# Normalised rows written once, and two products with the identity per tile in place of one transpose

## The chip, the cores and the metric

The kernel runs on one core of one Trainium2 chip. The metric is the device time of one execution in microseconds. Three runs of the kernel before took 489.95, 488.07 and 490.42 us; their median is 489.95.

## What is computed

Two images of 1024 tokens of 64 numbers pass through a linear attention with a given decay matrix; 128 text tokens are embedded and appended, so that 2 x 1152 tokens of 64 numbers are left. Then four steps follow, each of which adds its output to its input `h`, and each of which first normalises every token:

```python
def _layernorm(x, axis=-1, eps=1e-05):
    m = jnp.mean(x, axis=axis, keepdims=True)
    v = jnp.var(x, axis=axis, keepdims=True)
    return (x - m) / jnp.sqrt(v + eps)
...
h = h + _L0_attn_ref(_layernorm(h, axis=-1), ...)   # softmax over the queries, masked
h = h + _L0_ffn_ref(_layernorm(h, axis=-1), ...)    # two routed layers of 128, relu
h = h + _L1_attn_ref(_layernorm(h, axis=-1), ...)   # 8 heads, sigmoid weights
h = h + _L1_ffn_ref(_layernorm(h, axis=-1), ...)    # 8 experts, top 2, gelu
```

The last step also adds the normalised tokens themselves, since its experts' output is added to its input. Everything is fp32.

## The kernel before

The 2304 tokens lie as 18 tiles of 128 tokens, nine for each image, tokens on partitions and 64 numbers along the row. The order of the work on each engine is written out by hand, with semaphores between them. Stage "a" is the decay attention, "c" the first softmax attention, "d" the routed layers, "e" the attention with 8 heads and "f" the mixture of experts. Stages e and f are interleaved: 216 steps of scores (L862) and weighted values (L881), 36 steps to a chunk of 384 tokens, with the mixture of the chunk before between them.

A norm is made in parts (`NORM_PARTS`): two of 9 tiles for c and for d, parts of 9, 6 and 3 tiles for e, and six of 3 tiles for f. `norm_step` runs on VectorE: the sum (L379), the centred rows `xc` (L382), their squares (L386, or ScalarE at L405), the sum of squares (L389) and the variance (L391). GpSimd raises it to the power -1/2 (L332). Then VectorE multiplies and writes the normalised rows (L398). `xs` holds each tile's row twice side by side, 128 numbers to a token; `x2` is the same memory seen as tile, copy and number.

TensorE transposes such a tile of 128 by 128 with one call (L434 in `transpose_group` for c, d and e, L898 in `chunk_transposes` for f). The result in PSUM holds the transposed tile of 64 numbers by 128 tokens in partitions 0 to 63 and once more in 64 to 127. ScalarE or VectorE copies it to `x_t` (L446, L1268) or `xf` (L1296). The two copies are there because the products that follow use the array in quarters of 64 by 64: the upper rows of partitions feed one pair of quarters, the lower the other.

In time order the transposes stand so on TensorE: for c the first 9 tiles ahead of the last decay product (L575), and 4, 4 and 1 tiles between the first steps of c (L734); for d 9 tiles ahead of the last product of c (L749), then 8 and 1 after chunks 5 and 6 of the routed layers (L810); for e 9 tiles after the last output of d (L939), and 8 and 1 among the first steps (L959 to L962); for f 3 tiles in step 9 of each of the five chunks (L979) and 3 in the tail (L1039). On GpSimd, `d_bias_out` (L341) adds a bias to `h` behind each power for d, and L363 reads the normalised rows for the final sum of f.

Of the kernel before, what the change touches and what calls it, by code (L numbers as in the profile page):

```python
# [27 lines left out]
P = 128  # L28
B = 2
D = 64  # L30
# [64 lines left out]
def program(nc, x_stack, w_stack, w_plain, w_factors, w_late, gamma_t, w_br, w_poly, ids, turns, route, w_route, out):  # L95
    with ExitStack() as ctx:
        def sb(name, shape, dt=F32):
            return ctx.enter_context(nc.sbuf_tensor(name, shape, dt))
# [3 lines left out]
        def s(name):  # L102
            if name not in sems:
                sems[name] = ctx.enter_context(nc.semaphore(name))
            return sems[name]


        raw1 = sb("raw1", [P, 2048])
        xs = sb("xs", [P, NT * P])
        x_t = sb("x_t", [P, TOK])  # L110
        raw2 = sb("raw2", [P, NT * D + PAIRS * D + LAYERS * GROUPS])
        plain = sb("plain", [P, NK])
# [70 lines left out]
        res = mid[:, 3 * TOK:4 * TOK]  # L183
        wr = big[:, :].rearrange("p (g l n) -> p g l n", g=GROUPS, l=LAYERS)

        x2 = xs[:, :].rearrange("p (t r d) -> p t r d", r=2, d=D)
        wm = raw1[:, 0:HEADS * D]
        wv = raw1[:, HEADS * D:2 * HEADS * D]
        v_all = mid[:, :].rearrange("p (t n) -> p t n", n=HEADS * D)
# [129 lines left out]
        @block.gpsimd  # L319
        def _(pool):  # L320
            pool.memset(stat[:, 3, :], -0.5).then_inc(s("expo"), 1)
            pool.memset(powers_d, 0.0).then_inc(s("powers_zero"), 1)
            pool.memset(base_e, math.e).then_inc(s("base_e"), 1)
            pool.wait_ge(s("ids_in"), 16)
            for b in range(B):
                pool.indirect_dma_start(tok4[:, 0, b * TURNS:(b + 1) * TURNS], None, turns,
                                        bass.IndirectOffsetOnAxis(ap=idx[:, b:b + 1], axis=0)).then_inc(s("turns_in"), 16)

            def rstd(st, b):
                t = tiles_of(st, b)  # L330
                pool.wait_ge(s(st + "_var"), b + 1)
                pool.tensor_tensor(stat[:, 2, t], stat[:, 1, t], stat[:, 3, t], ALU.pow).then_inc(s(st + "_rstd"), 1)  # L332

            pool.wait_ge(s("expo"), 1)
            for b in range(B):
                rstd("c", b)

            def d_bias_out(b):
                t = slice(b * J, (b + 1) * J)
                pool.wait_ge(s("norm_xc"), nth("d", b))  # L340
                pool.tensor_tensor(h[:, t, :], h[:, t, :], plain[:, K_BOD:K_BOD + D].unsqueeze(1).broadcast_to([P, J, D]),  # L341
                                   ALU.add).then_inc(s("d_hb"), 1)

            pool.wait_ge(s("plain_rest_in"), 16)
            for l in range(LAYERS):
                ws = plain[:, K_WS + l * HID:K_WS + (l + 1) * HID]
                pool.tensor_tensor(ws, ws, ident, ALU.add).then_inc(s("ws_id"), 1)
            for b in range(B):
                rstd("d", b)
                d_bias_out(b)  # L350
            for n in range(3):
                rstd("e", n)

            for f in range(K):
                t = tiles_of("f", f)
                rstd("f", f)

                pool.wait_ge(s("f_xn"), f + 1)
                for i in range(KT):
                    if f:  # L360
                        pool.wait_ge(s("h5"), KT * (f - 1) + i + 1)
                    n = t.start + i
                    pool.tensor_tensor(parts[i][:, ME, :], h[:, n, :], x2[:, n, 0, :], ALU.add).then_inc(s("f_hx"), 1)  # L363

                if f == K - 1:
                    continue
                pool.wait_ge(s("f_logits"), f + 1)
                pool.tensor_tensor(gate[1][:, t, :], base_e.unsqueeze(2).broadcast_to([P, KT, ME]), gate[0][:, t, :],  # L368
                                   ALU.pow).then_inc(s("f_exp"), 1)


        def norm_step(dve, st, b, i):
# [19 lines left out]
            if i == 4:  # L392
                dve.wait_ge(s(st + "_rstd"), b + 1)
                if st == "d":
                    dve.wait_ge(s("c_tr"), 3 * (b + 1))
                if st == "e":
                    dve.wait_ge(s("d_tr"), 3 if b == 0 else 6)
                dve.tensor_tensor(x2[:, t, :, :], xc[:, t, :].unsqueeze(2).broadcast_to([P, n_t, 2, D]),  # L398
                                  stat[:, 2, t].unsqueeze(2).unsqueeze(3).broadcast_to([P, n_t, 2, D]), ALU.mult).then_inc(s(st + "_xn"), 1)

        def norm_act(act, b):

# [25 lines left out]
        def transpose_group(pe, st, n):  # L428
            t0, k = tr_tiles(st, n)
            before = [m for m in range(n) if tr_bank(st, m) == tr_bank(st, n)]  # L430
            if before:
                pe.wait_ge(s(st + "_xt"), before[-1] + 1)
            for i in range(k):
                m = pe.transpose(bank(tr_bank(st, n), i * P, (i + 1) * P), xs[:, (t0 + i) * P:(t0 + i + 1) * P], ident)  # L434
            m.then_inc(s(st + "_tr"), 1)

        def transposes_pe(pe, st, b):
# [40 lines left out]
        def _(pe):  # L478
# [416 lines left out]
            def chunk_transposes(f, bk):  # L895
                pe.wait_ge(s("f_xn"), f + 1)
                for i in range(KT):
                    m = pe.transpose(bank(bk, i * P, (i + 1) * P), xs[:, (f * KT + i) * P:(f * KT + i + 1) * P], ident)  # L898
                m.then_inc(s("f_tr"), 1)

            def router(f, bk):
# [752 lines left out]
```

## Time and profile before

| | us |
|---|---|
| median of three runs | 489.95 |
| the profiled execution | 488.15 |
| its span in the profile | 486.0 |
| TensorE busy | 447.4 |
| VectorE busy | 202.5 |
| ScalarE busy | 245.3 |
| GpSimd busy | 49.6 |

A stretch's times are us from the start of the span. PE is TensorE's products, PEld its weight loads, DVE VectorE, ACT ScalarE, POOL GpSimd. In a row of PE, "128*64" is the number of active rows and columns of the array, and "128x64" behind it partitions and streamed columns. "L434" is line 434 of the kernel. A bracket at a row's end is the idle time of the engine before it, and what ended it. The durations of single products overlap: each begins before the one ahead has drained, so a group's rate is read from its whole length and count. PEclk is the granted clock of TensorE, 1.00 for 2.4 GHz and 0.50 for 1.2 GHz.

### The profile page before, as it was taken

The numbers are of one execution on the slowest core, as the hardware profiler recorded it, in microseconds if no ns is written. First come the engines' busy times: TensorE is split into PE (matmuls) and PEld (weight loads), VectorE is DVE, ScalarE is ACT, GpSimd is POOL, SyncE is SP. The second block draws the span as 40 slices with busy tenths as digits, with TensorE's granted clock in tenths as the row PEclk, the third lists the DMA queues.
The fourth block names the chain that finished last, engine by engine and source line by source line (L and its number), as shares of the span: only waits on it lengthen the run. The fifth ranks groups of instructions, "written<-read, shape, count | busy, mean of one in ns | idle before, by whom it ended". The sixth has DMA issues, their size and how long they took to land.

```text
span 486.0 us, 16283 instructions
## 1 busy us (share of the span) xinstructions
PE 447.4 (92%) x7230; PEld 279.0 (57%) x7230; DVE 202.5 (42%) x418; ACT 245.3 (50%) x357; POOL 49.6 (10%) x49
## 2 busy tenths in 40 slices
PE   5999697797969999999999999999999999999962
PEld 2445475675845555646765676556654766567632
DVE  3676856853664322123242306122612233231556
ACT  2223453433235555656656575557565665566540
POOL 2001300201110000013001300031001300130010
PEclk9999899999969999999999999999999999999996
DMA  7933333300010000000000000000000000000000
GB/s 275 319 109 104 105 101 101 101 14 1 3 48 1 3 1 1 2 3 1 1 11 1 1 4 9 3 1 1 3 9 2 3 1 11 2 1 1 11 1 9
DMA packets 14725, 16.84 MB, mean 35 GB/s; under 512 B 4098, under 2 KB 12866, under 8 KB 14658
## 3 DMA queue, kind: packets, MB, share of 16 engines
q1 hardware_dynamic: 14594, 15.82, 10.4%
q8 instruction: 57, 0.93, 0.8%
q14 instruction: 10, 0.08, 0.1%
q0 software_dynamic: 64, 0.00, 0.0%
HBM read 15.22 MB, written 0.59 MB: 33 GB/s over the span
## 4 chain that ended last, share of the span: by engine, by line
PE 77%; issue 9%; DVE 8%; POOL 2%; ACT 2%; DMA 1%; ACTq 0%; SPq 0%; DVEq 0%; POOLq 0%
PE ps L862 26%; PE ps L881 25%; PE ps L535 3%; PE ps L519 2%; PE ps L670 2%; PE ps L834 2%; PE ps L717 2%; PE ps L434 2%; PE ps L825 2%; PE ps L788 2%; PE ps L931 1%; POOL stat L332 1%; PE ps L918 1%; DVE small L1189 1%; DVE xs L398 1%
## 5 line engine op out<-in xcount | busy, mean ns | idle before, releaser
L1540 ACT ACTIVATE big<-ps 128x768 f32<-128x768 f32 x216 | 175.0, 811 | 120.8 <-PE ps L862 119.5
L862 PE MATMUL ps<-big,x_t 64*64 64x384 f32 x1728 | 187.0, 485 | 0.2 <-DVE mid L1262 0.2
L881 PE MATMUL ps<-big,mid 64*64 64x384 f32 x1728 | 185.7, 482 | 0.0
L881 PEld LDWEIGHTS ps<-big,mid 64*64 64x64 f32 x1728 | 82.2, 133 | 57.1 <-issue 22.4
L862 PEld LDWEIGHTS ps<-big,x_t 64*64 64x64 f32 x1728 | 76.8, 133 | 41.9 <-issue 13.7
L332 POOL TENSOR_TENSOR stat<-stat 128x3 f32<-128x3 f32 (+2 forms) x13 | 16.3, 1256 | 383.0 <-DVE stat L391 383.0
L1256 DVE COPY big<-ps 128x384 f32<-128x384 f32 x24 | 13.4, 557 | 93.2 <-PE ps L825 93.2
L1499 ACT ACTIVATE mid<-ps,small 128x1152 f32<-128x1152 f32 (+7 forms) x18 | 16.0, 890 | 20.5 <-DVE small L1189 18.3
L368 POOL TENSOR_TENSOR big<-small,big 128x24 f32<-128x24 f32 x5 | 20.8, 4165 | 28.4 <-DVE big L1315 28.4
L670 PE MATMUL ps<-front,x_t 64*64 64x512 f32 (+6 forms) x160 | 17.2, 495 | 6.0 <-ACT mid L1499 5.3
L1079 DVE TENSOR_TENSOR front<-ps,mid 128x1024 f32<-128x1024 f32 x16 | 19.5, 1221 | 6.3 <-PE ps L519 6.3
L717 PE MATMUL ps<-mid 64*64 64x64 f32 x816 | 18.7, 225 | 3.5 <-DVE mid L1170 1.7
L1369 DVE TENSOR_REDUCE raw<-big 128x64 f32<-128x576 f32 x18 | 20.8, 1154 | 0.6
L717 PEld LDWEIGHTS ps<-mid 64*64 64x64 f32 x816 | 17.6, 137 | 6.0 <-issue 3.4
L1353 DVE TENSOR_TENSOR big<-ps,big 128x512 f32<-128x512 f32 x18 | 12.4, 690 | 17.7 <-PE ps L931 17.7
L788 PEld LDWEIGHTS ps<-mid,big 128*64 128x64 f32 x512 | 18.0, 138 | 2.8
L535 PE MATMUL ps<-front,big 64*64 64x512 f32 x128 | 18.3, 599 | 1.4 <-DVE front L1079 1.4
L1189 DVE TENSOR_REDUCE small<-ps 128x1 f32<-128x1152 f32 (+7 forms) x18 | 16.9, 936 | 5.3 <-PE ps L676 4.4
L398 DVE TENSOR_TENSOR xs<-tmp,stat 128x384 f32<-128x384 f32 (+2 forms) x13 | 14.2, 1097 | 9.6 <-POOL stat L332 9.6
L519 PE MATMUL ps<-front 64*64 64x512 f32 x128 | 17.7, 590 | 0.4 <-DVE front L1059 0.4
L1262 DVE COPY mid<-ps 128x512 f32<-128x512 f32 x13 | 9.0, 690 | 21.9 <-PE ps L834 21.9
L931 PEld LDWEIGHTS ps<-raw,big 64*64 64x64 f32 x576 | 14.0, 148 | 7.1 <-ACT big L1553 3.5
(155 smaller groups left out, 401.1 us busy)
## 6 DMA issues: line engine op xcount, KB each, us to landing
big<-w_route SPq DMA_DIRECT2D x64, 128.0 KB, 2.1
mid<-gamma_t SPq DMA_DIRECT2D x8, 512.0 KB, 7.4
big<-w_factors SPq DMA_DIRECT2D x1, 576.0 KB, 11.3
out<-raw SPq DMA_DIRECT2D x6, 96.0 KB, 1.8
front<-x_stack SPq DMA_DIRECT2D x2, 256.0 KB, 3.8
big<-w_stack SPq DMA_DIRECT2D x1, 292.0 KB, 2.9
plain<-w_plain SPq DMA_DIRECT2D x1, 288.0 KB, 10.3
big<-w_late SPq DMA_DIRECT2D x1, 256.0 KB, 3.1
```

Source lines behind the costliest of these rows:

```text
L332: pool.tensor_tensor(stat[:, 2, t], stat[:, 1, t], stat[:, 3, t], ALU.pow).then_inc(s(st + "_rstd"), 1)
L368: pool.tensor_tensor(gate[1][:, t, :], base_e.unsqueeze(2).broadcast_to([P, KT, ME]), gate[0][:, t, :], ALU.pow).then_inc(s("f_exp"), 1)
L519: m = pe.matmul(ps[k * D:(k + 1) * D, o:o + BANK], ka[r * D:(r + 1) * D, b, j * P + k * D:j * P + (k + 1) * D], qa[r * D:(r + 1) * D, b, : ...
L535: m = pe.matmul(ps[k * D:(k + 1) * D, o:o + BANK], va[r * D:(r + 1) * D, b, j, :], pa[n % RA][r * D:(r + 1) * D, k * BANK:(k + 1) * BANK], ...
L670: pe.matmul(ps[k * D:(k + 1) * D, o + c0:o + c1], x, gc[b][r * D:(r + 1) * D, c0:c1], start=True, stop=False, skip_group_check=True)
L717: m = pe.matmul(ps[k * D:(k + 1) * D, o:o + D], pc[n % RC][r * D:(r + 1) * D, q * P + k * D:q * P + (k + 1) * D], vs[n % RC][r * D:(r + 1) ...
L788: m = pe.matmul(ps[k * D:(k + 1) * D, d0 + g * GT:d0 + (g + 1) * GT], wr[:, c * DG + g, l, k * D:(k + 1) * D], hid[l][:, o + g * GT:o + (g ...
L862: m = pe.matmul(ps[k * D:(k + 1) * D, o:o + CH], x, g_ring[u % GR][hd * D:(hd + 1) * D, :], start=True, stop=True)
L881: m = pe.matmul(ps[hd * D:(hd + 1) * D, o:o + CH], v, pe_ring[r * D:(r + 1) * D, n % RING, hd, :], start=first, stop=last, skip_group_chec ...
L1189: dve.reduce_max(small[:, n % 2:n % 2 + 1], ps[:, o:o + w], AX_X, negate=True).then_inc(s("c_max"), 1)
L1369: dve.reduce_sum(h[:, n, :], parts[i].rearrange("p e d -> p d e"), AX_X).then_inc(s("h5"), 1)
L1540: act.activation(pe_ring[:, n % RING, :, :], ps[:, o:o + 2 * BANK].rearrange("p (h t) -> p h t", h=2)[:, :, 0:CH], ACT.Tanh, scale=0.5 * f ...
```

## The change

`xs` with its 18 x 128 columns becomes `xn` with 18 x 64, and the view `x2` goes. VectorE writes every normalised row once (L398). GpSimd's L363 reads it there. In `transpose_group` and `chunk_transposes` each call of `transpose` on 128 columns becomes two calls of `matmul`: the tile's 64 columns are the stationary operand, the identity of 128 columns streams, and the first product writes PSUM partitions 0 to 63, the second 64 to 127 of the same columns. Waits, semaphores, banks, groups and order are as before.

```diff
--- before.py
+++ after.py
@@ -106,7 +106,7 @@
 
 
         raw1 = sb("raw1", [P, 2048])
-        xs = sb("xs", [P, NT * P])
+        xn = sb("xn", [P, NT, D])
         x_t = sb("x_t", [P, TOK])
         raw2 = sb("raw2", [P, NT * D + PAIRS * D + LAYERS * GROUPS])
         plain = sb("plain", [P, NK])
@@ -183,7 +183,6 @@
         res = mid[:, 3 * TOK:4 * TOK]
         wr = big[:, :].rearrange("p (g l n) -> p g l n", g=GROUPS, l=LAYERS)
 
-        x2 = xs[:, :].rearrange("p (t r d) -> p t r d", r=2, d=D)
         wm = raw1[:, 0:HEADS * D]
         wv = raw1[:, HEADS * D:2 * HEADS * D]
         v_all = mid[:, :].rearrange("p (t n) -> p t n", n=HEADS * D)
@@ -360,7 +359,7 @@
                     if f:
                         pool.wait_ge(s("h5"), KT * (f - 1) + i + 1)
                     n = t.start + i
-                    pool.tensor_tensor(parts[i][:, ME, :], h[:, n, :], x2[:, n, 0, :], ALU.add).then_inc(s("f_hx"), 1)
+                    pool.tensor_tensor(parts[i][:, ME, :], h[:, n, :], xn[:, n, :], ALU.add).then_inc(s("f_hx"), 1)
 
                 if f == K - 1:
                     continue
@@ -395,8 +394,7 @@
                     dve.wait_ge(s("c_tr"), 3 * (b + 1))
                 if st == "e":
                     dve.wait_ge(s("d_tr"), 3 if b == 0 else 6)
-                dve.tensor_tensor(x2[:, t, :, :], xc[:, t, :].unsqueeze(2).broadcast_to([P, n_t, 2, D]),
-                                  stat[:, 2, t].unsqueeze(2).unsqueeze(3).broadcast_to([P, n_t, 2, D]), ALU.mult).then_inc(s(st + "_xn"), 1)
+                dve.tensor_tensor(xn[:, t, :], xc[:, t, :], stat[:, 2, t].unsqueeze(2).broadcast_to([P, n_t, D]), ALU.mult).then_inc(s(st + "_xn"), 1)
 
         def norm_act(act, b):
 
@@ -431,7 +429,9 @@
             if before:
                 pe.wait_ge(s(st + "_xt"), before[-1] + 1)
             for i in range(k):
-                m = pe.transpose(bank(tr_bank(st, n), i * P, (i + 1) * P), xs[:, (t0 + i) * P:(t0 + i + 1) * P], ident)
+                for r in range(2):
+                    o = tr_bank(st, n) * BANK + i * P
+                    m = pe.matmul(ps[r * D:(r + 1) * D, o:o + P], xn[:, t0 + i, :], ident, start=True, stop=True)
             m.then_inc(s(st + "_tr"), 1)
 
         def transposes_pe(pe, st, b):
@@ -895,7 +895,9 @@
             def chunk_transposes(f, bk):
                 pe.wait_ge(s("f_xn"), f + 1)
                 for i in range(KT):
-                    m = pe.transpose(bank(bk, i * P, (i + 1) * P), xs[:, (f * KT + i) * P:(f * KT + i + 1) * P], ident)
+                    for r in range(2):
+                        o = bk * BANK + i * P
+                        m = pe.matmul(ps[r * D:(r + 1) * D, o:o + P], xn[:, f * KT + i, :], ident, start=True, stop=True)
                 m.then_inc(s("f_tr"), 1)
 
             def router(f, bk):
```

## Rows read from the trace of the kernel before

**Rows 1.** The page, section 1: busy us, share of the span, instructions.

```profile
PE 447.4 (92%) x7230; PEld 279.0 (57%) x7230; DVE 202.5 (42%) x418; ACT 245.3 (50%) x357; POOL 49.6 (10%) x49
```

**Rows 2.** Stretch: us, busy PE, PEld, DVE, ACT, POOL, granted clock, DMA share, GB/s.

```profile
60.60:66.60 6.00, 6.00 (x181) 4.71 (x180) 3.31 (x9) 3.96 (x8) 0.00 (x0) 1.00 0.34 96
...
92.00:95.60 3.60, 1.46 (x52) 1.24 (x52) 3.07 (x3) 0.04 (x2) 1.85 (x2) 1.00 0.39 111
95.60:99.00 3.40, 3.04 (x41) 2.69 (x41) 1.44 (x7) 1.80 (x5) 0.00 (x0) 0.50 0.28 80
...
99.00:100.00 1.00, 1.00 (x45) 0.78 (x48) 0.00 (x0) 0.75 (x2) 0.00 (x0) 0.98 0.00 0
...
136.70:146.70 10.00, 7.24 (x61) 5.28 (x65) 6.48 (x14) 4.00 (x7) 2.17 (x2) 0.50 0.17 56
...
153.00:157.00 4.00, 4.00 (x45) 1.92 (x41) 1.58 (x3) 1.62 (x2) 0.00 (x0) 1.00 0.00 0
...
200.00:252.07 52.07, 52.07 (x753) 33.16 (x749) 16.44 (x40) 31.65 (x41) 5.89 (x5) 1.00 0.02 4
```

**Rows 3.** Groups by line and shape: busy us, mean ns, idle before.

```profile
L434 PE MATMUL ps<-plain,xs 128*128 128x128 f32 x54 | 10.3, 333 | 5.0 <-DVE raw L1227 3.3 <-DVE xs L398 1.4 <-ACT x_t L446 0.2
...
L386 DVE TENSOR_TENSOR tmp<-tmp 128x192 f32<-128x192 f32 x7 | 2.5, 357 | 0.2
...
L386 DVE TENSOR_TENSOR tmp<-tmp 128x576 f32<-128x576 f32 x3 | 2.2, 749 | 0.0
```

**Rows 4.** The order in time on PE, transposes at the upper clock.

```profile
42.65 1.09 PE L434 MATMUL ps<-plain,xs 128*128 128x128 f32 x8
...
60.61 0.66 PE L434 MATMUL ps<-plain,xs 128*128 128x128 f32 x4
```

**Rows 5.** The order in time on PE, and one piece of the chain of waits.

```profile
102.49 0.71 PE L784 MATMUL ps<-mid,plain 128*64 128x288 f32 x4 [1.06 <-ACT mid L1512]
103.00 1.11 PE L788 MATMUL ps<-mid,big 128*64 128x36 f32 x32
...
121.89 1.07 PE ps L799 x36
```

**Rows 6.** The order in time, PE and ACT, first transposes.

```profile
43.34 1.27 ACT L446 COPY x_t<-ps 128x512 f32<-128x512 f32 x3 [0.82 <-PE ps L434]
...
43.98 0.33 PE L434 MATMUL ps<-plain,xs 128*128 128x128 f32 x1 [0.24 <-ACT x_t L446]
44.24 0.66 PE L535 MATMUL ps<-front,big 64*64 64x512 f32 x4
```

**Rows 7.** The order in time, before the second block, by engine.

```profile
92.53 2.55 DVE L398 TENSOR_TENSOR xs<-tmp,stat 128x1152 f32<-128x1152 f32 x1 [0.97 <-POOL stat L332]
...
95.95 1.14 PE L717 MATMUL ps<-mid 64*64 64x64 f32 x32 [1.68 <-DVE mid L1170]
```

**Rows 8.** The order in time, second norm of the second block.

```profile
109.93 1.41 POOL L341 TENSOR_TENSOR raw<-raw,plain 128x576 f32<-128x576 f32 x1
109.99 2.55 DVE L398 TENSOR_TENSOR xs<-tmp,stat 128x1152 f32<-128x1152 f32 x1 [1.14 <-POOL stat L332]
...
112.60 1.09 PE L434 MATMUL ps<-plain,xs 128*128 128x128 f32 x8 [1.41 <-DVE xs L398]
```

**Rows 9.** The order in time, first norm of the last attention.

```profile
131.90 1.36 DVE L398 TENSOR_TENSOR xs<-tmp,stat 128x1152 f32<-128x1152 f32 x1 [1.37 <-POOL stat L332]
...
138.73 2.15 PE L434 MATMUL ps<-plain,xs 128*128 128x128 f32 x9 [3.31 <-DVE raw L1227]
...
141.61 0.92 PE L825 MATMUL ps<-x_t,raw 64*64 64x192 f32 x8 [0.72 <-ACT x_t L446]
```

**Rows 10.** The order in time, last chunk.

```profile
468.37 0.56 DVE L398 TENSOR_TENSOR xs<-tmp,stat 128x384 f32<-128x384 f32 x1 [0.96 <-POOL stat L332]
...
468.99 0.55 PE L898 MATMUL ps<-plain,xs 128*128 128x128 f32 x3 [0.36 <-DVE xs L398]
```

**Rows 11.** Group by line and shape, a transpose call of 64 columns.

```profile
L597 PE MATMUL ps<-plain,big 128*64 128x128 f32 x2 | 0.4, 286 | 0.0
```

## The prediction

> **What bounds the kernel now.** Read the page's busy shares first: TensorE is busy for 447.4 of 486.0 us, and no other engine for more than 245.3 [rows 1]. Then the busy time by stretch: in a whole chunk of the last stage TensorE is busy for all 52.07 us, VectorE for 16.4 and ScalarE for 31.7; TensorE is also full in the two stretches 60.6 to 66.6 and 153 to 157, where transposes of the first and of the last attention stand [rows 2]. So what lengthens TensorE's list there lengthens the kernel one for one, and what shortens VectorE there is worth nothing. It is otherwise around four norms: before two of them VectorE's write of the normalised rows holds up everything [rows 7, 8], before a third it is on the chain too [rows 9], and the last is in the tail [rows 10].
>
> **The price of one tile on TensorE.** Before, a tile of 128 tokens is one instruction, as L434 has 54 [rows 3] and L898 has 3 in each of six chunks [rows 10], for 72 tiles. Four of them take 0.66 us and eight take 1.09 [rows 4]: four more cost 0.43, so 0.11 us a tile at 2.4 GHz. At 1.2 GHz it is twice that, 0.21; nine take 2.15 us there with the first one's start and the last one's end [rows 9].
> After, a tile is two products, each with 128 rows, 64 active columns and 128 streamed columns. An fp32 product here is two instructions: L799 is 9 tiles by 2 halves and has 36 [rows 5]. The trace has no product of this width, so I bound it by neighbours. L799's 36 instructions of 64 streamed columns take 1.07 us, 0.119 us for the four that serve both halves of one tile. L784's four of 288 columns take 0.51 us (from 102.49 until L788 starts at 103.00) [rows 5]. A transpose streams 128 columns in 0.108 us, 0.84 ns each; four instructions of 288 columns one after the other at that rate would take 0.97 us. So the two column halves run side by side. For 128 columns a line between the two neighbours gives 0.119 + 64/224 x 0.39 = 0.23 us, and two passes at the transposes' rate give 0.22. I take 0.22: **+0.11 us a tile at the upper clock, +0.21 at the lower** (ends +0.10 and +0.13).
>
> **The saving on VectorE.** The write of 9 tiles is 1152 elements a partition and takes 1.36 us alone [rows 9]; a product of two SBUF operands over 576 elements takes 0.75 [rows 3]. So −0.61 us. For 3 tiles it is 0.56 [rows 10] against 0.36 for 192 elements [rows 3]: −0.20 us. Where GpSimd's bias add starts just before it, the 9-tile write takes 2.55 us [rows 7, 8] and ends 1.2 us after GpSimd's end [rows 8], the time of 1152 elements. It looks as if VectorE stands still while GpSimd's add runs and only then streams, so halving the elements saves the same 0.6 and not half of 2.55.
>
> **Site by site**, in order of time.
> - First norm of the first attention (42.65 us): the first copy to x_t starts at 43.34 [rows 6], when four transposes have landed, and the ninth waits for it until 43.98. New: four tiles end at about 43.80, the copy at 44.38, the eighth tile is issued by 44.45, so the wait vanishes; the ninth ends its issue at 44.7 and the next product starts there instead of at 44.24. +0.45. VectorE's shorter write is hidden: TensorE waited for a ScalarE copy.
> - Second half of that norm, 4 + 4 + 1 tiles (from 60.61): TensorE is busy without a hole [rows 2]. 9 x 0.11 = +1.0. VectorE's saving is hidden by the same full TensorE.
> - First norm of the second block (92.5 us): the write runs 92.53 to 95.07, and VectorE's next reduction, an exponential and TensorE's products at 95.95 follow it [rows 7]. −0.6. Then come 9 tiles at the lower clock: the stretch 95.6 to 99.0 stands at 0.50 [rows 2]. If that low stretch ends where it ended, 2.6 us are left for tiles that start at 96.4: six tiles of 0.43 fit, and three at 0.22 follow, ending at 99.65 against 99.16. Net +0.5 (+1.3 if all nine stay low).
> - Its second norm (110 us): TensorE waits 1.41 us for the write [rows 8]; −0.6, then 8 tiles, +0.88; the ninth is hidden by ScalarE's queue. Net +0.3.
> - First norm of the last attention (131.9): the write holds back two sums of VectorE that lead to the output product and so to the transposes at 138.73 [rows 9]. −0.6. Then 9 tiles at the lower clock. Four end near 140.1, eight near 141.8, and the last copy and the first product behind it (L825) come 1.1 us later than its 141.61. The products behind run at the lower clock until about 146.7 [rows 2]; what a delay pushes past that end runs twice as fast, so half comes back: +0.55.
> - Late tiles of the last attention (153.5): full TensorE. 9 x 0.11 = +1.0.
> - Five chunks of the mixture, 15 tiles, full TensorE [rows 2]: 15 x 0.11 = +1.65.
> - The last chunk: +0.33 on TensorE, −0.2 on VectorE, both in the chain [rows 10]: +0.1.
> GpSimd's reads of the rows change their stride and nothing else: 0, covered by their place behind the write and ahead of a sum much later. No wait is added and none is removed, so no queue gets a new holder.
> Sum: 0.45 + 1.0 + 0.5 + 0.3 + 0.55 + 1.0 + 1.65 + 0.1 = **+5.5 us**. The profiled execution took 488.15 us (486.0 of span and 2.15 around it), which gives 493.7. It lies 1.8 below the median of the runs shown, 489.95; on the median it is 495.5. The two runs near 488 and the two near 490 differ by about what one more low stretch of the clock costs (half of 3.4 us), so both kinds are to be expected of the new kernel too, and I give the number on the median.
>
> **Rivals.**
> - *The clock turns kinder.* From 92.0 until the fall at 95.6 TensorE was busy for 1.46 of 3.60 us; with the write 0.6 us shorter the hole is shorter, while the idle 1.41 us at 111.2 was followed by no fall [rows 2, 8]. Without the fall the second block's first norm gives −0.6 for the write, −0.5 for the products before the tiles and about 0 for nine tiles at 0.22 against 0.21: −1.1 in place of +0.5. Alternatively the low stretch from 136.7 ends sooner, since TensorE now has 3.8 us of solid work there in place of 1.95: a piece of it as long as that from 95.6 to 99.0, run at twice the speed, gives −1.7. Either gives 493.8 to 493.9, both 492.2. Against it: the low stretch of 95.6 to 99.0, filled for two thirds by transposes, was followed by the upper level as it was [rows 2]. The Trainium skill's page "TensorE: Matmul & The Clock Gate", section Part 4: PE-mode transpose, says that work in transpose mode does not count as busy for the clock in the same way. By that rule products would lift the clock earlier than transposes, which is this rival; the rise at 99.0 speaks against it. Chance 0.22.
> - *The clock turns worse*, or the low stretches grow with the work: +1.3 and +1.1 in place of +0.5 and +0.55, and one more stretch of 1.7: 497 to 499. Chance 0.10.
> - *Not slower.* If an identity product were issued as a single pass, both halves side by side would cost 0.11 us a tile, as before, and only VectorE's savings stay: −0.6 three times and −0.2, 488 on the median. For it: a 128x64 block at L597 is transposed with one instruction [rows 11]. Against it: L597 is a transpose call, every plain product has two instructions. It decides from where a tile costs under 0.03 us more than now: without the savings the sum is 7.5 us, 68 times 0.11, against 2.0 saved. The Trainium skill's page "TensorEngine Tiling (Array Packing)", section Restrictions, says that column tiling switches fp32 transpose mode off; no row here shows such a pair. Chance 0.06.
> - *The halves run one after the other.* Then a tile costs 0.44 us, +0.33: three times the 7.5 us less the 2.0 saved, so +20: 510. The side-by-side rows speak against it. Chance 0.02.
>
> **How the numbers follow.** Forecast, with the clock as it is: 0.60, 494.3 to 496.7. The cases above take the other 0.40. The range leaves out 510, 488 and the corner in which both clock gains come: 492.3 to 499. A measurement of this kernel can tell about 0.5% (2.45 us) from no change. Faster needs the single-pass case and more: 0.03. Within 0.5% are the rest of that case and half of the kinder clock (a gain of 2.2 to 3.9 us on the forecast): 0.12. Slower: 0.85.
>
> **What would show it.** Four instructions a tile (216 for L434's tiles and 72 for L898's); a pitch near 0.11 us from pair to pair; the write at about 1.95 us at the two norms with GpSimd's add and 0.75 alone; the chunk at 52.07 + 3 x 0.11 = 52.4 us; the ninth tile at 42.65 without its wait. A chunk that does not grow would show that TensorE had room; a chunk that grows by 1 us would show halves in series. I am wrong if the low stretches of the granted clock move by one or more.

## The result, and the profile after

| | before | changed |
|---|---|---|
| median, us | 489.01 (4 runs) | 496.31 (4 runs, 494.69 to 496.49) |
| ratio | | 1.014, 95% interval 1.010 to 1.018 |
| profiled execution, us | 488.15 | 494.69 |
| its span | 486.0 | 492.5 |

The changed kernel is slower, by 7.3 us of the medians and by 6.5 of the two profiled executions; the forecast was +5.5, 495.5 us, in a range of 492.3 to 499. Here and below the medians are of all runs, while ratios and intervals leave out runs more than 1.5% above the fastest of their kernel.

The page of the changed kernel, section 1 and the clock line of section 2 (before: [rows 1]; there TensorE had 7230 products):

```profile
PE 453.9 (92%) x7446; PEld 286.3 (58%) x7446; DVE 198.1 (40%) x418; ACT 245.4 (50%) x357; POOL 49.1 (10%) x49
...
PEclk9999899999989999999999999999999999999997
```

TensorE has 216 instructions more and is busy for 6.5 us more; VectorE has the same number and is busy for 4.4 less.

Groups by line and shape in the changed kernel, which answer to [rows 3] and to L597 in [rows 11]:

```profile
L434 PE MATMUL ps<-plain,xn 128*64 128x128 f32 x216 | 15.5, 297 | 4.1 <-DVE raw L1229 3.3 <-DVE xn L397 0.8
...
L397 DVE TENSOR_TENSOR xn<-tmp,stat 128x576 f32<-128x576 f32 x5 | 6.4, 1282 | 3.8 <-POOL stat L331 3.8
...
L900 PE MATMUL ps<-plain,xn 128*64 128x128 f32 x72 | 5.3, 281 | 0.2 <-DVE xn L397 0.2
L362 POOL TENSOR_TENSOR big<-raw,xn 128x64 f32<-128x64 f32 x18 | 5.2, 319 | 2.8 <-DVE xn L397 2.8
...
L397 DVE TENSOR_TENSOR xn<-tmp,stat 128x192 f32<-128x192 f32 x7 | 2.5, 358 | 5.8 <-POOL stat L331 5.8
```

Four instructions a tile, 216 for 54 tiles and 72 for 18. The small write takes 0.36 us.

The order in time on TensorE, changed kernel: the first transposes, which answer to [rows 6], then those of two successive chunks (the chunk before: [rows 2]):

```profile
43.45 2.22 PE L434 MATMUL ps<-plain,xn 128*64 128x128 f32 x36
45.59 1.09 PE L535 MATMUL ps<-front,big 64*64 64x512 f32 x8
...
223.66 0.88 PE L900 MATMUL ps<-plain,xn 128*64 128x128 f32 x12
...
276.05 0.77 PE L900 MATMUL ps<-plain,xn 128*64 128x128 f32 x10
```

The last row ends with the window that was asked for, so it counts 10 of the chunk's 12; it is likewise in the pairs of chunks below. Nine tiles stand in one piece, without the wait that the ninth had; the product behind them starts 2.14 us after the first tile in place of 1.59. The first tile itself starts at 43.45 in place of 42.65 [rows 4]: 0.80 us of the difference between the two profiles lie ahead of the first changed product, 0.7 of them in the first 8 us of the span. The chunk takes 52.39 us, from 223.66 to 276.05, in place of 52.07.

The norms of the second block in the changed kernel, in order of time by engine. They answer to [rows 7, 8], and to two products of the kernel before that stand behind the tiles there:

```profile
99.16 0.81 PE L717 MATMUL ps<-mid 64*64 64x64 f32 x40
...
113.62 0.71 PE L784 MATMUL ps<-mid,plain 128*64 128x288 f32 x4
```

The changed kernel:

```profile
96.43 1.41 POOL L340 TENSOR_TENSOR raw<-raw,plain 128x576 f32<-128x576 f32 x1
...
96.50 1.95 DVE L397 TENSOR_TENSOR xn<-tmp,stat 128x576 f32<-128x576 f32 x1 [0.97 <-POOL stat L331]
...
99.33 0.70 PE L717 MATMUL ps<-mid 64*64 64x64 f32 x32 [1.96 <-DVE mid L1172]
99.96 2.22 PE L434 MATMUL ps<-plain,xn 128*64 128x128 f32 x36
102.11 0.81 PE L717 MATMUL ps<-mid 64*64 64x64 f32 x40
...
112.95 1.95 DVE L397 TENSOR_TENSOR xn<-tmp,stat 128x576 f32<-128x576 f32 x1 [1.15 <-POOL stat L331]
...
114.95 1.97 PE L434 MATMUL ps<-plain,xn 128*64 128x128 f32 x32 [0.81 <-DVE xn L397]
116.75 0.66 PE L784 MATMUL ps<-mid,plain 128*64 128x288 f32 x4
```

The write takes 1.95 us at both, 0.6 less than before. At the first norm the products run at the upper clock: L717's 32 take 0.70 us in place of 1.14, and nine tiles of twice the work take about what nine took.

The first norm of the last attention in the changed kernel, which answers to [rows 9]:

```profile
136.59 0.76 DVE L397 TENSOR_TENSOR xn<-tmp,stat 128x576 f32<-128x576 f32 x1 [1.37 <-POOL stat L331]
...
142.82 3.68 PE L434 MATMUL ps<-plain,xn 128*64 128x128 f32 x36 [3.30 <-DVE raw L1229]
147.21 0.56 PE L825 MATMUL ps<-x_t,raw 64*64 64x192 f32 x8 [0.72 <-ACT x_t L446]
```

Stretches of the changed kernel with their clock (us, busy PE, PEld, DVE, ACT, POOL, granted clock, DMA share, GB/s):

```profile
57.40:63.80 6.40, 5.74 (x87) 4.10 (x91) 3.40 (x5) 1.71 (x4) 1.23 (x2) 0.50 0.34 102
...
99.20:103.00 3.80, 3.67 (x112) 3.31 (x116) 1.27 (x7) 2.33 (x7) 0.00 (x0) 1.00 0.16 41
...
122.30:125.30 3.00, 3.00 (x40) 2.42 (x38) 0.46 (x1) 0.32 (x2) 0.00 (x0) 0.50 0.02 5
...
142.70:145.80 3.10, 2.98 (x28) 3.01 (x30) 1.59 (x5) 0.59 (x1) 1.96 (x2) 0.50 0.58 181
```

All low stretches have moved or changed their length. Before there were three between 50 and 150 us, of 3.4, 3.4 and about 10 us (55, 96 and 137 us); now three of 6.8, 3.4 and 3.4 (57, 122 and 142). So the difference of two single profiles is the change plus a different course of the clock, and the experiments have to part the two.

### The profile page after: what moved, and what is told of

The parts are those of the page before. It is cut to its first block, busy times and chain, and to the rows that moved or that the text cites. A ratio compares the mean times of both kernels' runs of the same rounds, so it can differ in the third digit from the quotient of the medians.

```text
span 492.5 us, 16715 instructions
## 1 busy us (share of the span) xinstructions
PE 453.9 (92%) x7446; PEld 286.3 (58%) x7446; DVE 198.1 (40%) x418; ACT 245.4 (50%) x357; POOL 49.1 (10%) x49
## 4 chain that ended last, share of the span: by engine, by line
PE 77%; issue 9%; DVE 9%; POOL 2%; ACT 2%; DMA 1%; ACTq 0%; SPq 0%; DVEq 0%; POOLq 0%
PE ps L862 26%; PE ps L881 25%; PE ps L434 3%; PE ps L535 3%; PE ps L519 2%; PE ps L670 2%; PE ps L717 2%; PE ps L788 2%; PE ps L825 2%; PE ps L933 1%; POOL stat L331 1%; PE ps L834 1%; DVE small L1191 1%; PE ps L784 1%; PE ps L920 1%
## 5 line engine op out<-in xcount | busy, mean ns | idle before, releaser
L862 PE MATMUL ps<-big,x_t 64*64 64x384 f32 x1728 | 187.1, 485 | 0.3 <-DVE mid L1264 0.3
L862 PEld LDWEIGHTS ps<-big,x_t 64*64 64x64 f32 x1728 | 76.9, 133 | 42.0 <-issue 14.6
L1501 ACT ACTIVATE mid<-ps,small 128x1152 f32<-128x1152 f32 (+7 forms) x18 | 16.0, 890 | 19.2 <-DVE small L1191 17.1
L670 PE MATMUL ps<-front,x_t 64*64 64x512 f32 (+6 forms) x160 | 17.1, 488 | 6.9 <-ACT mid L1501 6.1
L717 PE MATMUL ps<-mid 64*64 64x64 f32 x816 | 18.9, 229 | 3.0 <-DVE mid L1172 2.0
L717 PEld LDWEIGHTS ps<-mid 64*64 64x64 f32 x816 | 17.9, 140 | 5.6 <-issue 2.8
L788 PEld LDWEIGHTS ps<-mid,big 128*64 128x64 f32 x512 | 19.0, 144 | 3.3 <-issue 0.9
L1355 DVE TENSOR_TENSOR big<-ps,big 128x512 f32<-128x512 f32 x18 | 12.4, 690 | 17.2 <-PE ps L933 17.2
L434 PE MATMUL ps<-plain,xn 128*64 128x128 f32 x216 | 15.5, 297 | 4.1 <-DVE raw L1229 3.3
L788 PE MATMUL ps<-mid,big 128*64 128x36 f32 x512 | 18.2, 229 | 0.0
L1521 ACT ACTIVATE mid<-mid 128x288 f32<-128x288 f32 x16 | 6.9, 443 | 21.6 <-DVE mid L1219 21.6
```

What stands on the lines that cost most here:

```text
L434: m = pe.matmul(ps[r * D:(r + 1) * D, o:o + P], xn[:, t0 + i, :], ident, start=True, stop=True)
L670: pe.matmul(ps[k * D:(k + 1) * D, o + c0:o + c1], x, gc[b][r * D:(r + 1) * D, c0:c1], start=True, stop=False, skip_group_check=True)
L717: m = pe.matmul(ps[k * D:(k + 1) * D, o:o + D], pc[n % RC][r * D:(r + 1) * D, q * P + k * D:q * P + (k + 1) * D], vs[n % RC][r * D:(r + 1) ...
L788: m = pe.matmul(ps[k * D:(k + 1) * D, d0 + g * GT:d0 + (g + 1) * GT], wr[:, c * DG + g, l, k * D:(k + 1) * D], hid[l][:, o + g * GT:o + (g ...
L862: m = pe.matmul(ps[k * D:(k + 1) * D, o:o + CH], x, g_ring[u % GR][hd * D:(hd + 1) * D, :], start=True, stop=True)
```

## The experiments

**The changed kernel again, and its two halves alone.** Three kernels, with a fourth below, ran beside the kernel before on one chip. The first is the changed kernel unaltered.

> The changed kernel once more, beside the partial ones, on the same chip. Theory A (a tile costs 0.11 us more at the upper clock and 0.21 at the lower, VectorE's shorter write gives 2.0 back on the path): 5.5 us over the kernel before, and 1 to 2 us more or less with where the low stretches of TensorE's clock fall, so 5 to 8. Rival B (the change also moves the clock for good, since products stand where transposes stood): a steady share of the difference would be in the length of the low stretches, and the mean granted clock of all its runs would lie on one side of the kernel before's.

Measured: 496.42 us median (495.58 to 496.89) against 488.68; ratio 1.014, interval 1.011 to 1.017. So the size of 7 to 8 us stands. The sign that rival B named for itself came too: the mean granted clock of the six runs is 0.969 to 0.971, and that of 21 of the 23 runs of the kernel before 0.973 or more. The profile of one of them (496.19 us) shows where:

```profile
56.30:63.10 6.80, 6.21 (x75) 3.83 (x73) 3.47 (x8) 2.41 (x4) 2.14 (x3) 0.50 0.39 111
121.20:127.90 6.70, 6.70 (x92) 5.28 (x92) 0.91 (x2) 1.19 (x3) 0.00 (x0) 0.50 0.01 2
141.70:148.40 6.70, 4.11 (x36) 3.74 (x36) 3.48 (x10) 1.41 (x4) 2.17 (x2) 0.50 0.29 86
```

These are three low stretches of 6.8 us, 20.5 us in all. The first profile of the kernel before has 17.1 us of them there and the first of the changed kernel 13.7. TensorE is busy in them, taken whole, for 17.2, 13.7 and 12.5 us. (The changed kernel's first profile is the fastest of its first four runs and has their highest mean granted clock, 0.981; two of the others have 0.971, as here.) Work at the lower clock takes twice as long, so half of that is what the clock costs: by this estimate 1.7 us more here than in the kernel before.

The second keeps VectorE's double write and takes the products; the same edit stands in `chunk_transposes`:

```diff
-                m = pe.transpose(bank(tr_bank(st, n), i * P, (i + 1) * P), xs[:, (t0 + i) * P:(t0 + i + 1) * P], ident)
+                for r in range(2):
+                    o = tr_bank(st, n) * BANK + i * P
+                    m = pe.matmul(ps[r * D:(r + 1) * D, o:o + P], x2[:, t0 + i, r, :], ident, start=True, stop=True)
...
```

> VectorE still writes each row twice side by side, TensorE makes the two copies by two products that read either copy. Theory A: 7.5 us over the kernel before, 2.0 over the changed kernel, since only the write's saving is missing. Rival C (the write was never on the path that decides, TensorE alone sets the time): the same as the changed kernel, within 0.5 us. The chunk of the last stage is 52.39 us as in the changed kernel by both.

Measured: 496.14 us median, ratio 1.015 (1.011 to 1.018). By the medians that is the same as the changed kernel, as rival C had it, and not 2.0 us over it. But its clock was higher: the mean granted clock of its six runs is 0.967 to 0.984, 0.975 in the middle, and its profile has 10.2 us of low stretches between 50 and 150 us in place of 20.5.

The third keeps the transposes and takes the single write. The second copy is left out: GpSimd sets it to zero once at the start, and TensorE's first transposes wait for that, so the output isn't the reference's:

```diff
...
-                dve.tensor_tensor(x2[:, t, :, :], xc[:, t, :].unsqueeze(2).broadcast_to([P, n_t, 2, D]),
-                                  stat[:, 2, t].unsqueeze(2).unsqueeze(3).broadcast_to([P, n_t, 2, D]), ALU.mult).then_inc(s(st + "_xn"), 1)
+                dve.tensor_tensor(x2[:, t, 0, :], xc[:, t, :], stat[:, 2, t].unsqueeze(2).broadcast_to([P, n_t, D]), ALU.mult).then_inc(s(st + "_xn"), 1)
...
```

> TensorE transposes 128 columns with one instruction as before; VectorE writes only the first copy, and the second is set to zero once by GpSimd at the start, so the lower copy of the transposed rows is zero and the output is not the reference's. Theory A: 2.0 us under the kernel before (0.6 at each of the two norms of the second block, 0.6 at the first norm of the last attention, 0.2 in the tail), the write takes 1.95, 1.95 and 0.75 us there. Rival C: no change. In the chunks of the last stage both expect 52.07 us as before.

Measured: 487.32 us median, ratio 0.996 (0.993 to 0.998): 1.4 us under the kernel before, where 2.0 were expected, so the write is on the path, against rival C. The medians of the second and the third kernel, +7.5 and −1.4, don't add up to the changed kernel's +7.7; the traces do, where both are at one clock. At the second norm of the second block, from the start of the write to the next product of the layer, all at the upper clock. First the kernel with the products alone, then the one with the single write alone (before: [rows 8], and L784 there at 113.62):

```profile
113.72 2.55 DVE L398 TENSOR_TENSOR xs<-tmp,stat 128x1152 f32<-128x1152 f32 x1 [1.14 <-POOL stat L332]
...
116.33 1.97 PE L436 MATMUL ps<-plain,xs 128*64 128x128 f32 x32 [1.41 <-DVE xs L398]
118.13 0.66 PE L786 MATMUL ps<-mid,plain 128*64 128x288 f32 x4
```

```profile
109.95 1.95 DVE L399 TENSOR_TENSOR xs<-tmp,stat 128x576 f32<-128x576 f32 x1 [1.14 <-POOL stat L333]
...
111.95 1.09 PE L434 MATMUL ps<-plain,xs 128*128 128x128 f32 x8 [0.81 <-DVE xs L399]
112.97 0.71 PE L785 MATMUL ps<-mid,plain 128*64 128x288 f32 x4
```

| from the write's start to that product, us | | against before |
|---|---|---|
| before | 113.62 − 109.99 = 3.63 | |
| products alone | 118.13 − 113.72 = 4.41 | +0.78 |
| single write alone | 112.97 − 109.95 = 3.02 | −0.61 |
| changed | 116.75 − 112.95 = 3.80 | +0.17 |

0.78 − 0.61 = 0.17: at this place the two halves add up to the hundredth. So both terms are real, and what covers the write's saving in whole runs is the clock: in the profile of the products alone TensorE is busy for 9.0 us in low stretches ahead of the tail, against 17.2 in the profile of 496.19 us, which by the same estimate is 4.1 us in its favour.

**The mixture alone.** The same edit as in the second kernel, in `chunk_transposes` only.

> Two products in place of a transpose only in the mixture's 18 tiles, 3 in each chunk; the rows are still written twice, all other transposes are as before. Theory A: the chunk goes from 52.07 to 52.39 us (three tiles of 0.11), five times, and 0.33 us in the tail: 2.0 us over the kernel before. If TensorE had room in the chunk, it stays at 52.07 and the difference is 0.3.

Measured: 491.64 us median, ratio 1.0045 (1.002 to 1.007), 1.0 to 3.4 us over the kernel before; the 2.0 of the sum lies inside. In its trace the chunk takes 273.25 − 220.85 = 52.40 us, as expected, and not 52.07.

**Halves apart, and products twice.** What sets the price of a tile? In the changed kernel's `chunk_transposes` the first edit turns the loops round, the second issues each product twice:

```diff
-                for i in range(KT):
-                    for r in range(2):
+                for r in range(2):
+                    for i in range(KT):
```

```diff
-                    for r in range(2):
+                    for r in range(4):
...
-                        m = pe.matmul(ps[r * D:(r + 1) * D, o:o + P], xn[:, f * KT + i, :], ident, start=True, stop=True)
+                        m = pe.matmul(ps[r % 2 * D:(r % 2 + 1) * D, o:o + P], xn[:, f * KT + i, :], ident, start=True, stop=True)
```

> The changed kernel, but in the mixture's three tiles all products for partitions 0 to 63 are issued first and all for 64 to 127 behind them. Same instructions, same columns, same bytes. Theory A (a tile costs 0.22 us and not 0.44 because neighbours in the list use the two column halves at the same time): the chunk goes from 52.39 to 53.05 us (3 tiles of 0.22 more), less by up to 0.2 if the last product of the first half and the first of the second overlap. Rival D (what sets the price is the number of instructions or weight loads): stays at 52.39.

> The changed kernel, but each of the mixture's products is issued twice into the same place, four products a tile in place of two. Theory A: a pair of products for both halves costs 0.22 us, so the chunk goes from 52.39 to 53.05 us. If TensorE had hidden room in the chunk: less than half of that.

Two successive chunks on TensorE, first with the halves apart, then with the products twice:

```profile
223.40 1.15 PE L900 MATMUL ps<-plain,xn 128*64 128x128 f32 x12
...
276.06 0.76 PE L900 MATMUL ps<-plain,xn 128*64 128x128 f32 x7
```

```profile
224.48 1.53 PE L900 MATMUL ps<-plain,xn 128*64 128x128 f32 x24
...
277.52 1.20 PE L900 MATMUL ps<-plain,xn 128*64 128x128 f32 x18
```

Twice the products make the chunk 277.52 − 224.48 = 53.04 us, 0.65 more than 52.39: 0.22 us a pair, and no hidden room. With the halves apart it is 52.66, 0.27 more and not 0.65. So the count of instructions alone doesn't set the price, since the count is unchanged. My picture that only neighbours overlap falls too: in this trace the first product for the upper half starts 0.28 us after the first for the lower, with three of the six instructions for the lower half still to come. The single executions took 496.06 and 499.40 us.

**GpSimd's bias add behind the write.** Why did the write take 2.55 us? In the kernel before, and in the changed one:

```diff
-                pool.wait_ge(s("norm_xc"), nth("d", b))
+                pool.wait_ge(s("d_xn"), b + 1)
```

> The kernel before, but GpSimd's bias add of the second block waits for VectorE's write of the normalised rows, in place of starting 0.06 us ahead of it. Theory A (VectorE's write stands still for GpSimd's add and only then streams): the write takes 1.36 in place of 2.55 us at both norms, the first moves everything behind it 1.2 us forward, the second 1.2: 2.4 us under the kernel before, plus or minus what the clock does. Rival E (the write is slow there for another reason, such as its own operands): it still takes 2.55 us and the time is unchanged.

> The changed kernel with the same move of GpSimd's bias add. Theory A: the write takes 0.75 in place of 1.95 us at both norms; 2 to 2.4 us under the changed kernel, still 4 to 5 over the kernel before. Rival E: 1.95 us as before, no change.

The write and the add at the first norm, first in the kernel before with the add moved, then in the changed one:

```profile
96.51 1.36 DVE L398 TENSOR_TENSOR xs<-tmp,stat 128x1152 f32<-128x1152 f32 x1 [0.97 <-POOL stat L332]
...
97.94 1.40 POOL L341 TENSOR_TENSOR raw<-raw,plain 128x576 f32<-128x576 f32 x1 [1.47 <-DVE xs L398]
```

```profile
95.35 0.76 DVE L397 TENSOR_TENSOR xn<-tmp,stat 128x576 f32<-128x576 f32 x1 [0.97 <-POOL stat L331]
...
96.19 1.40 POOL L340 TENSOR_TENSOR raw<-raw,plain 128x576 f32<-128x576 f32 x1 [0.87 <-DVE xn L397]
```

2.55 becomes 1.36 and 1.95 becomes 0.76: the same 1.2 us in both, whatever the write's length. VectorE's write stood still for the add. Rival E falls. The times: for the changed kernel 491.26 us, ratio to the kernel before 1.005 (1.003 to 1.007). That is 2.8 us over the kernel before where 4 to 5 were expected, and 4.4 (by the ratios) to 5.2 us (by the medians) under the changed kernel, which ran on another chip, where 2 to 2.4 were; for the kernel before 488.83 us, ratio 0.998 (0.995 to 1.001), no certain gain where 2.4 were expected. Its runs spread from 484.98 to 493.36 us, the lowest four within 0.5 us of 485.2. In the one profile of each the clock accounts for both misses. Between 50 and 150 us, first the kernel before with the add moved, then the changed one:

```profile
50.00:150.00 100.00, 81.59 (x1899) 62.77 (x1890) 60.47 (x122) 37.34 (x80) 14.15 (x10) 0.88 0.19 57
```

```profile
50.00:150.00 100.00, 83.34 (x2040) 64.65 (x2036) 59.69 (x124) 39.39 (x82) 13.56 (x10) 0.93 0.20 57
```

In the first, TensorE is busy for 21.1 us in low stretches ahead of the tail, 7.4 more than in the first profile of the kernel before: half of it, 3.7 us, is more than the 2.4 gained. In the second it is 11.2 us, 6.0 less than in the profile of 496.19 us: 3.0 us beside the 2.4.

**The kernel before, once more.**

> The kernel before once more with a profile, for a second look at where its clock is low. Theory A (the place and number of the low stretches is a matter of the single execution): the stretch at 55 to 62 us is 6.8 us long here as in the profiles of the changed kernel and of the partial kernels, or a stretch is missing or added elsewhere, and the time is in 487.4 to 492. Rival B (transposes and products leave a different clock behind): the same low stretches as in the first profile, 3.4 us at the first attention and 10.2 ahead of the last.

This execution took 496.38 us, outside the 487.4 to 492 expected and 8 more than the median of the other 11 of the same kernel on that chip (487.60 to 490.59). Its stretches:

```profile
57.00:63.30 6.30, 5.93 (x92) 4.29 (x92) 3.90 (x6) 1.42 (x4) 1.54 (x2) 0.50 0.38 108
98.00:104.00 6.00, 5.64 (x89) 4.30 (x91) 2.37 (x9) 2.55 (x7) 0.00 (x0) 0.50 0.13 37
122.00:131.50 9.50, 9.50 (x122) 7.05 (x120) 1.68 (x3) 1.47 (x3) 0.00 (x0) 0.50 0.02 3
146.00:155.00 9.00, 7.33 (x61) 5.37 (x65) 5.47 (x12) 4.00 (x7) 2.17 (x2) 0.50 0.20 62
```

The same product (L862 at 218.98 in the first profile) starts at 227.50 here, 8.52 us later, and all that came before 165 us; from there on nothing changes. The first 0.66 are there already at the first transposes, ahead of any low stretch. Adding up TensorE's busy time in the low stretches ahead of the tail gives 13.7 us in the first profile and 30.5 in this one; half of the difference is 8.4. So one kernel, unchanged, can vary by some 8 us with where and how often its clock is low; this execution is an extreme, as only 2 of the 23 runs beside the first four experiments lie above 491. The low stretches ahead of the tail in every profile without filled holes, in us:

| profile | near 57 | 86 to 104 | 121 to 132 | ahead of the last attention |
|---|---|---|---|---|
| before | 3.4 | 3.4 | none | 10.2 |
| before, once more | 6.8 | 6.8 | 10.2 | 10.2 |
| mixture alone | 6.8 | 3.4 and 3.4 | none | 6.8 |
| before, add behind | 6.8 | 3.4 and 3.4 | 3.4 | 6.8 |
| single write alone | 6.8 | none | none | 6.8 |
| products alone | 6.8 | none | none | 3.4 |
| changed | 6.8 | none | 3.4 | 3.4 |
| changed, again | 6.8 | none | 6.8 | 6.8 |
| halves apart | 6.8 | none | 3.4 | 3.4 |
| products twice | 6.8 | none | 3.4 | 3.4 |
| changed, add behind | 6.8 | none | none | 6.8 |

The first column says that the 3.4 of the first profile of before was the exception. No kernel that was profiled twice shows one steady pattern, against rival B. But a part of rival B stays open. The five kernels with transposes outside the mixture have 6.8 or 10.2 us ahead of the last attention, and four of them a fall near 100; the six with products have 3.4 or 6.8, and none there. Which of three things does this, the kind of the instruction, the longer solid work or the shorter wait ahead of it, none of these runs separates: the single write alone also has no fall near 100.

**TensorE's holes filled.** Products of no use, into free PSUM banks, stand where TensorE waits ahead of the falls. The function and one of the four calls (4, 3, 2 and 4 rounds):

```diff
+            def fill(rounds, banks, w, x):
+                for _ in range(rounds):
+                    for r in range(2):
+                        for k in range(2):
+                            pe.matmul(ps[k * D:(k + 1) * D, banks[r] * BANK:banks[r] * BANK + CH], w[r * D:(r + 1) * D, k * D:(k + 1) * D],
+                                      x[r * D:(r + 1) * D, :], start=True, stop=True)
...
+                if n == 0:
+                    pe.wait_ge(s("a_relu"), 6)
+                    fill(4, (5, 7), x_t[:, 0:P], gc[0][:, 0:CH])
```

> The kernel before with products of no use in TensorE's holes, into free PSUM banks: 4 rounds of 0.65 us in the hole ahead of the first attention's third step, 3 rounds ahead of the transposes of the second block, 2 ahead of its second norm, 4 ahead of the transposes of the last attention. If what scatters the times and hides the price is the clock that falls behind these holes (theory A), the low stretches between 50 and 150 us vanish or become rare, the runs lie closer together, and the time is 3 to 5 us under the kernel before. If the clock does not follow TensorE's holes, it costs up to 2 us and the stretches stay.

> The changed kernel with the same products in the holes. With the clock held up every tile costs 0.11 us and VectorE's shorter write saves 0.6 at three norms and 0.2 in the tail. Theory A: 5.2 us over the kernel before with its holes filled (0.45 + 1.0 + 0.4 + 0.3 + 0.4 + 1.0 + 1.65 + 0.1), so what the measured 7 to 8 us of the two original kernels have above the forecast's 5.5 is the clock. Rival F (the sum of the forecast is short of a term that has nothing to do with the clock): the difference stays at 7 us or more.

Measured: the kernel before with its holes filled 487.80 us, ratio 0.994 (0.991 to 0.997); the changed kernel 489.36, ratio to the kernel before 1.001 (0.997 to 1.005). The first is 1.4 to 4.6 us under the kernel before, where 3 to 5 were expected. Nine of the changed kernel's 12 runs lie between 488.73 and 489.48, the other three between 494.71 and 495.34 with a lower mean granted clock (0.981 against 0.989 to 0.995): the filling doesn't hold the clock up in every execution. The stretch 50 to 150 us, in the changed kernel, then with its holes filled, then in the kernel before with its holes filled:

```profile
50.00:150.00 100.00, 81.46 (x2004) 64.24 (x1995) 59.27 (x121) 37.51 (x79) 13.48 (x10) 0.93 0.20 57
```

```profile
50.00:150.00 100.00, 89.11 (x2194) 67.11 (x2186) 61.64 (x126) 40.44 (x84) 13.49 (x10) 1.00 0.20 57
```

```profile
50.00:150.00 100.00, 87.62 (x2028) 65.24 (x2020) 63.89 (x124) 38.31 (x81) 14.09 (x10) 0.95 0.20 57
```

The changed kernel's clock never fell there; the other's fell twice (85 and 119 us, 3.4 and 6.8 us long), so the medians, 1.6 us apart where 5.2 were expected, again mix the change with the clock. But each site can now be read where both are at the upper clock, as the difference between the starts of the same products just ahead of it and just behind. For the second row of the table these are, first in the kernel before, then in the changed one, (67.51 − 61.42) − (66.13 − 61.02) = 0.98:

```profile
61.02 0.66 PE L434 MATMUL ps<-plain,xs 128*128 128x128 f32 x4
...
66.13 0.66 PE L670 MATMUL ps<-front,x_t 64*64 64x256 f32 x8
```

```profile
61.42 1.09 PE L434 MATMUL ps<-plain,xn 128*64 128x128 f32 x16
...
67.51 0.66 PE L670 MATMUL ps<-front,x_t 64*64 64x256 f32 x8
```

| site | forecast, clock up | measured |
|---|---|---|
| 9 tiles, first norm | +0.45 | +0.57 |
| 9 tiles, second half of that norm | +1.0 | +0.98 |
| second block, first norm | +0.4 | +0.1 |
| second block, second norm | +0.3 | +0.8 |
| last attention, first norm | +0.4 | +0.3 |
| last attention, late tiles | +1.0 | +1.0 |
| five chunks | +1.65 | +1.6 |
| tail | +0.1 | +0.1 |
| sum | 5.3 | 5.4 |

The expectation adds its eight terms up as 5.2; they make 5.3. At the second norm of the second block the filling itself takes the place of the wait for the write, so its saving of 0.6 is lost there; without the filling that site costs +0.17 (above), and the sum is 4.8. The two profiled spans, 486.8 and 487.2 us, are only 0.4 apart: in the kernel before TensorE worked for 10.2 us at the lower clock between 50 and 150 us, and half of that, 5.1, is nearly all of the 5.4. So rival F, a missing term that has nothing to do with the clock, has nothing left to stand on in this pair.

**Both together, on the kernel before.** The bias add behind the write, and the holes filled, with 2 rounds in place of 3 and 1 in place of 2 where the add's wait is gone, and three small fillings more.

> The kernel before with both things that helped: GpSimd's bias add behind VectorE's write, and products of no use in TensorE's holes, now also 4 half rounds ahead of the first attention's thirteenth scores, where two profiles showed the clock fall at 84 to 87 us, and one round each ahead of the second input product and of the late output product of the second block. Theory A: the bias add gives 2.4 us less 0.5 to 1 that the filled hole had covered, the clock stays up in most runs: 482 to 485 us, under both kernels. If the clock fell for another reason than the holes, it stays at 486 to 488.

Measured: 483.16 us median (482.61 to 484.96, 6 runs), ratio 0.989 (0.986 to 0.991). It beats both kernels, with transposes and the double write as before. Its stretch has one low piece of 3.4 us left:

```profile
50.00:150.00 100.00, 89.93 (x2096) 64.96 (x2092) 63.36 (x127) 40.94 (x84) 14.15 (x10) 0.98 0.20 57
```

## Why the prediction came out, and where its steps were off

- *The price of a tile.* Right. The pair of products costs 0.22 us against 0.11. The chunk went from 52.07 to 52.39 us as written, and doubling the products added 0.65.
- *The write.* Right: 1.95 us where GpSimd's add comes first, 0.36 for three tiles. That VectorE stands still for the add was an inference from one pair of rows; moving the add showed it.
- *First transposes.* +0.45 forecast, +0.55 in the profiles (2.14 less 1.59). The nine of its second half: +1.0 forecast, +0.9 in the profiles.
- *First norm of the second block.* This step failed as the forecast put it. It let the clock fall as before and counted +0.5; in the profile the clock stayed up, and from the write's start to L717 behind the tiles it is 102.11 − 96.50 = 5.61 us in place of 99.16 − 92.53 = 6.63: −1.0, near the −1.1 of the rival with the kinder clock.
- *Its second norm.* +0.3 forecast, +0.17 measured.
- *First norm of the last attention.* From the write's start to L825, 10.62 us in place of 9.71: +0.9, where the sum had −0.6 and +1.7 up to this point. Then 1.4 us came back, and not 0.55, since the low stretch was 3.4 us long in place of 10: the site ends at −0.5 in place of +0.55. That is the other gain of the rival with the kinder clock.
- *The clock as it is.* This step failed: the forecast rests on it, and the prediction's own sign of being wrong, that low stretches move by one or more, came. I took the one profile's low stretches for the kernel's. The rivals gave the clock 1.7 to 3.3 us either way; the same kernel, unchanged, later took some 8 us more in its low stretches.

How far the changed kernel's products lag behind the same ones of the kernel before, in the first two profiles, and where they gain it:

| piece | us | forecast |
|---|---|---|
| start to the first transposes | +0.80 | 0 |
| first transposes | +0.55 | +0.45 |
| up to its second half, with the low stretch near 57 of 6.8 us in place of 3.4 | +2.17 | 0 |
| second half | +0.90 | +1.0 |
| up to the second block | −0.45 | 0 |
| its first norm, no low stretch | −1.02 | +0.5 |
| its second norm | +0.17 | +0.3 |
| up to the last attention, with the new low stretch at 122 | +1.56 | 0 |
| its first norm, shorter low stretch | −0.53 | +0.55 |
| its late tiles | +0.99 | +1.0 |
| five chunks | +1.63 | +1.65 |
| tail | −0.28 | +0.1 |
| sum | +6.5 | +5.5 |

- *Luck.* Both gains of the kinder clock came, the corner that the prediction left out of its range at 492.2 us. That the time still fell into the range owes to two low stretches elsewhere and to the later start, none of which is in the sum. The price of a tile and of the write were right by their mechanism; that the total of whole runs lay within 1 us of the forecast (496.3 against 495.5; +7.3 against +5.5) was in part luck.
- *The size.* At the upper clock the change costs 4.8 us (5.4 with the holes filled); medians of runs gave 7.3 and 7.7. The interval of the first ratio is 4.9 to 8.7 us. In a typical pair of profiles, 496.19 against 488.15 us, 1.7 of the rest are the clock by the estimate above and 0.6 the later start of the first transposes (43.25 against 42.65), which varies in every kernel's profiles, from 42.65 to 44.00; some 0.9 us are left without a name. Why a typical execution of the changed kernel meets more low clock than one of the kernel before (with the holes filled it met less) stays open. The Trainium skill (page "TensorE: Matmul & The Clock Gate", section Part 4: PE-mode transpose) says that work in transpose mode doesn't count as busy for the clock in the same way. The shorter stretches ahead of the last attention with products, 3.4 or 6.8 us against 6.8 or 10.2, agree with that, but there the products are also twice the work of the transposes, so it isn't shown; the stretch near 57 us was as long with either.

## What to carry to other kernels

Making a second copy on the engine that sets the time costs more than a longer write on one that mostly waits, even where that write is on the chain; price both per tile and multiply by the sites where each is last. Before reading a difference of 1% from two profiles of a kernel with holes on TensorE, compare the low stretches of its clock, and judge sites by differences between the same two products. An operation of GpSimd that starts just ahead of VectorE's critical one can cost nearly its whole length (1.2 of 1.4 us here): order it behind.

## What the runs showed of the hardware that I had not expected

- The place and the number of the low stretches vary between executions of the same kernel: 17 us of them between 50 and 156 us in one, 34 in another, and some 8 us of time.
- Useless products in four holes raised the granted clock between 50 and 150 us from 0.93 to 1.00 in the profiled executions and took about 7 us off the changed kernel's median (496.4 to 489.4, in two sets of runs, with ratios of 1.014 and 1.001 to the kernel before beside them).
- Products for the two column halves need not be neighbours to overlap: three tiles' products grouped by half cost 0.27 us more than interleaved ones, not 0.65.
